# A windowed-attention stack on eight cores: q and k in two banks in turn, the output projection summed once per tile, feed-forward pieces over six slots

## What was changed

Six things are altered. (1) q and k go to two PSUM banks in turn, bank 0 and the bank that held the output projection's sum; the squares have two buffers, and PE projects unit n+1 in slot n, ScalarE squaring it there. (2) The output projection is summed in one run of eight matmuls per tile, into columns of the bank that also takes v and the transposed probabilities, so v's projection and the transposes of the next slot wait until DVE has read the sum; for tiles 0, 2 and 4 the run comes two slots later. (3) The rounding of each tile's input moves from DVE to ACT, the remainder from DVE to POOL. (4) The rotary tables take one DVE operation per tile instead of two, with a pre-rolled scale, and the epsilon is added by a small reduction. (5) The feed-forward stages are placed anew: normalization in the slot of the statistics, two of three up-projections one slot earlier, residual one slot after the down-projection. (6) Each engine's order within a slot is new; a one-column Gelu on ScalarE stands ahead of the squares in a chunk's second slot.

```diff
-WINDOW_SLOTS = (3, 2, 3, 2, 2)
-K_LAG, V_LAG, QT_LAG, S_LAG, MAX_LAG, EXP_LAG, PT_LAG, O_LAG, NORM_LAG, OT_LAG, Y_LAG, YW_LAG = (
-    1, 1, 2, 3, 4, 4, 5, 5, 6, 6, 6, 7)
-RAW_RING, V_RING, ROT_RING, NORM_RING, Q_RING, SCORE_RING, PROB_RING, PT_RING, O_RING = 3, 4, 3, 2, 2, 2, 2, 2, 2
+LATE_SUMS = (0, 2, 4)
+K_LAG, V_LAG, QT_LAG, S_LAG, MAX_LAG, EXP_LAG, PT_LAG, O_LAG, NORM_LAG, OT_LAG = (
+    1, 1, 2, 3, 4, 4, 5, 5, 6, 6)
+RAW_RING, V_RING, ROT_RING, NORM_RING, Q_RING, SCORE_RING, PROB_RING, PT_RING, O_RING, OT_RING = (
+    3, 4, 3, 2, 2, 2, 2, 2, 2, 2 * QUADS)
 STORE_TURNS = 2
+def sum_slot(g):
+    return (g + 1) * QUADS - 1 + OT_LAG + (2 if g % TILES in LATE_SUMS and g < DEPTH * TILES - 1 else 0)
+SUMMED_AT = {sum_slot(g): g for g in range(DEPTH * TILES)}
+def summed(n):
+    return sum(slot <= n for slot in SUMMED_AT)
 def chunk_slot(f):
     l, c = divmod(f, NCH)
-    return l * UL + (CHUNKS[c][-1] + 1) * QUADS - 1 + (Y_LAG if f == DEPTH * NCH - 1 else YW_LAG)
+    return sum_slot(l * TILES + CHUNKS[c][-1])
 CHUNK_AT = {chunk_slot(f): f for f in range(DEPTH * NCH)}
...
+        QK_PS, VP_PS, QT_PS, SO_PS, F_PS = (bank[0], bank[5]), bank[1], bank[2], bank[3:5], bank[6:8]
+        PT_PS, OT_PS, Y_PS = VP_PS[:, QC:2 * QC], QT_PS[:, 0:2 * P], VP_PS[:, 0:P]
         O_AT = 2 * GK
         both = pair[:].rearrange("p (g n) -> p g n", g=2)
         score_ps = both[:, :, 0:2 * GK].rearrange("p g (c k) -> p g c k", c=2)
         out_ps = both[:, :, O_AT:O_AT + VC].rearrange("p g (c d) -> p g c d", c=2)
-        END_PS = (QK_PS, VP_PS, QT_PS)
+        END_PS = (QK_PS[0], VP_PS, QT_PS)
...
                 dve.wait_ge(scales_in[l % 2], (l // 2 + 1) * 16)
-                dve.tensor_tensor(tables[:, l % 2, t, :, 0, :], rotary_sb[:, t, :, 0, :], scales[:, l % 2], ALU.mult)
-                dve.tensor_tensor(tables[:, l % 2, t, :, 1, :].rearrange("p s (a d) -> p s a d", a=2),
-                                  rotary_sb[:, t, :, 1, :].rearrange("p s (a d) -> p s a d", a=2),
-                                  scales[:, l % 2].rearrange("p s (a d) -> p s a d", a=2)[:, :, ::-1], ALU.mult).then_inc(tables_set, 1)
+                dve.tensor_tensor(tables[:, l % 2, t], rotary_sb[:, t], scales[:, l % 2], ALU.mult).then_inc(tables_set, 1)
...
-            def window(g, step):
-                l, t = divmod(g, TILES)
-                side = g % 2
-                columns = X[:, WIN + t * P:WIN + (t + 1) * P]
-                if step == 0:
-                    if l == 0:
-                        dve.wait_ge(a_x, 1 if t == 0 else 2)
-                    else:
-                        dve.wait_ge(x_ready, (l - 1) * NCH + chunk_of_tile(t) + 1)
-                    dve.wait_ge(x_seam, l + 1)
-                    wait(dve, proj_done, (g - 1) * QUADS)
-                    dve.tensor_copy(xw[:, side, 0], columns).then_inc(xw_high, 1)
-                else:
-                    dve.wait_ge(xw_high, g + 1)
-                    dve.tensor_tensor(xw[:, side, 1], columns, xw[:, side, 0], ALU.subtract).then_inc(xw_ready, 1)
+            def first_window():
+                columns = X[:, WIN:WIN + P]
+                dve.wait_ge(x_seam, 1)
+                dve.tensor_copy(xw[:, 0, 0], columns).then_inc(xw_high, 1)
+                dve.wait_ge(xw_high, 1)
+                dve.tensor_tensor(xw[:, 0, 1], columns, xw[:, 0, 0], ALU.subtract).then_inc(xw_ready, 1)
...
                 for i in range(tiles):
-                    last = dve.bn_aggr(fmv[:, i, :], fstat[:, i, :])
+                    last = dve.bn_aggr(fmv[:, i, 0:2], fstat[:, i, :])
                 last.then_inc(faggr_done, 1)
                 dve.wait_ge(faggr_done, f + 1)
-                dve.tensor_scalar(fvar[:, 0:tiles], fmv[:, 0:tiles, 1], EPS, None, ALU.add).then_inc(eps_done, 1)
+                dve.tensor_reduce(fvar[:, 0:tiles], fmv[:, 0:tiles, 1:3], AX.X, ALU.add).then_inc(eps_done, 1)
...
                     normalize_out(u)
                 if (u := unit(n, MAX_LAG)) is not None:
                     subtract_max(u)
-                if (u := unit(n, YW_LAG)) is not None and u % QUADS == QUADS - 1 and u < UNITS - 1:
-                    write_y(u)
-                if (f := chunk(n, 5)) is not None:
-                    residual(f)
-                if (f := chunk(n, 2)) is not None:
-                    shift_of(f)
+                if (f := chunk(n, 4)) is not None:
+                    gated(f, 2)
                 if (f := chunk(n, 1)) is not None:
                     stats(f)
                 if result(n, "stats") == 0:
                     result_stats(0)
-                next_window = n < UNITS - QUADS and j_now == (
-                    WINDOW_SLOTS[(n // QUADS + 1) % TILES] if n >= QUADS else QUADS - 1)
-                if (f := chunk(n, 4)) is not None:
-                    gated(f, 2)
                 if (u := unit(n, 0)) is not None:
                     rotate(u)
-                if (f := chunk(n, 5)) is not None and f % NCH == 0 and f // NCH < DEPTH - 1:
-                    dve.wait_ge(x_ready, f + 1)
-                    clear_seam()
-                if next_window:
-                    window(n // QUADS + 1, 0)
-                    window(n // QUADS + 1, 1)
                 if (u := unit(n, 0)) is not None:
                     sum_squares(u)
+                if (f := chunk(n, 1)) is not None:
+                    shift_of(f)
                 if (f := chunk(n, 3)) is not None:
                     gated(f, 0)
                     gated(f, 1)
-                if unit(n, Y_LAG) == UNITS - 1:
-                    write_y(UNITS - 1)
+                if (f := chunk(n, 5)) is not None:
+                    residual(f)
+                    if f % NCH == 0 and f // NCH < DEPTH - 1:
+                        dve.wait_ge(x_ready, f + 1)
+                        clear_seam()
+                if (g := SUMMED_AT.get(n)) is not None:
+                    write_y(g)
                 if n == RESULT_SLOTS["sum"][0]:
                     result_sum(0)
                 if n < UNITS:
...
+                    if n < UNITS - QUADS and n % QUADS == QUADS - 1:
+                        g = n // QUADS + 1
+                        c = WIN + g % TILES * P
+                        pool.wait_ge(xw_high, g + 1)
+                        pool.tensor_tensor(xw[:, g % 2, 1], X[:, c:c + P], xw[:, g % 2, 0], ALU.subtract).then_inc(xw_ready, 1)
                     pool.wait_ge(rot_done, u + 1)
                     pool.tensor_tensor(k_cos, k_cos, k_sin, ALU.add).then_inc(ksum_done, 1)
...
+                    if (f := chunk(n, 1)) is not None:
+                        tiles = chunk_columns(f)[1]
+                        pool.wait_ge(eps_done, f + 1)
+                        pool.tensor_tensor(frs[:, 0:tiles], fvar[:, 0:tiles], half_neg[:, 0:tiles],
+                                           ALU.pow).then_inc(frs_done, 1)
                     pool.wait_ge(rnorm_done, u + 1)
                     pool.wait_ge(ksum_done, u + 1)
...
-                    pool.wait_ge(y_written, u // QUADS + 1)
+                if (g := SUMMED_AT.get(n)) is not None and g % TILES == 0:
+                    pool.wait_ge(y_written, g + 1)
...
             def keep_oT(u):
                 act.wait_ge(oT_done, u + 1)
-                act.activation(oT[:, u % O_RING, :], OT_PS, ACT.Copy).then_inc(o_kept, 1)
+                wait(act, y_done, u // QUADS - 1)
+                act.activation(oT[:, u % OT_RING, :], OT_PS, ACT.Copy).then_inc(o_kept, 1)
...
             def take_squares(u):
                 act.wait_ge(proj_done, u + 1)
-                wait(act, ssq_done, u)
-                act.activation(square[:].rearrange("p h d -> p (h d)"), QK_PS, ACT.Square).then_inc(square_done, 1)
+                wait(act, ssq_done, u - 1)
+                act.activation(square[:, u % 2].rearrange("p h d -> p (h d)"), QK_PS[u % 2], ACT.Square).then_inc(square_done, 1)
...
+            def cast_window(g):
+                l, t = divmod(g, TILES)
+                if l == 0:
+                    act.wait_ge(a_x, 2)
+                else:
+                    act.wait_ge(x_ready, (l - 1) * NCH + chunk_of_tile(t) + 1)
+                act.wait_ge(x_seam, l + 1)
+                wait(act, proj_done, (g - 1) * QUADS)
+                act.activation(xw[:, g % 2, 0], X[:, WIN + t * P:WIN + (t + 1) * P], ACT.Copy).then_inc(xw_high, 1)
+            take_squares(0)
             for n in range(SLOTS):
-                late = n < UNITS and chunk(n, 4) is not None
-                if n == 3:
+                if n == QUADS - 1:
                     keep_input(1)
-                if (u := unit(n, 0)) is not None:
+                    cast_window(1)
+                if (u := unit(n, PT_LAG)) is not None:
+                    keep_pT(u)
+                if (u := unit(n, V_LAG)) is not None:
+                    keep_v(u)
+                if (u := unit(n, OT_LAG)) is not None:
+                    keep_oT(u)
+                if (f := chunk(n, 3)) is not None:
```

(175 more changed lines are left out.)

2 lines of the change are left out of this document (removed).

## What the kernel has to compute

```python
for i in range(6):                                    # DEPTH
    x = attn_layer(shift_tokens(x), Wqkv[i], q_scale[i], k_scale[i], Wo[i]) + x
    x = ffn_layer(shift_tokens(x), ln_g[i], ln_b[i], W1[i], b1[i], W2[i], b2[i]) + x

# attn_layer: 16 heads of 64, windows of 32 tokens that see themselves and the window before
q, k, v = split(x @ Wqkv)                             # 128 -> 3 x 1024
q = l2norm(q) * qs;  k = l2norm(k) * ksc
q = q * cos * scale + rotate_half(q) * sin * scale
k = k * cos / scale + rotate_half(k) * sin / scale
attn = softmax(masked(8 * q @ k.T));  out = (attn @ v) @ Wo   # 1024 -> 128

# ffn_layer
xn = layernorm(x) * g + bln
a, gate = split(xn @ W1 + b1)                         # 128 -> 2 x 341
return a * gelu(gate) @ W2 + b2
```

## Where the time went without the edit

| what | value |
|---|---|
| time, median of 3 (lowest to highest) | 681.91 us (678.72 to 693.24) |
| the profiled execution's own time | 680.49 us |
| its span, slowest core (all cores) | 678.4 us (671.7 to 678.4) |
| PE busy | 564.3 us (83%) |
| DVE busy | 561.3 us (83%) |
| POOL busy | 459.3 us (68%) |
| ACT busy | 408.2 us (60%) |
| mean granted TensorE clock, die 0 / die 1 | 0.959 / 0.960 |
| DVE, L605 and L606 (adding a tile's sum to the residual) | 8.2 and 8.9 us, 30 times each |
| DVE, L668 (sum of squares, 120 times) | 81.2 us, no idle time before it |
| ACT, L888 (squares of a unit, 120 times) | 71.6 us, 104.3 us idle before it, 97.6 of them on PE L1018 |
| PE, L1171 (output projection, 480 matmuls) | 74.0 us, 277 ns each |

### One profiled run, no edit

One profiled execution on the slowest core, in us unless ns is written; L12 is line 12 of the kernel. 1 busy time (PEld: TensorE's weight loads), 2 busy tenths in 40 slices (PEclk: granted clock), 3 DMA queues, 4 the chain that ended last, 5 costly groups with the idle time before them and its releaser, 6 DMA issues. The chain is left out here.

```text
span 678.4 us, 30278 instructions; the slowest of 8 cores (671.7 to 678.4 us)
## 1 busy us (share of the span) xinstructions
PE 564.3 (83%) x12120; PEld 453.6 (67%) x12120; DVE 561.3 (83%) x1677; ACT 408.2 (60%) x1041; POOL 459.3 (68%) x452
## 2 busy tenths in 40 slices
PE   5557998988988978988988988898988988998863
PEld 5335776776777766777766766676776776777642
DVE  3688998888898878898888896888888897898534
ACT  1325666666766656766666765666756656766531
POOL 1449987786777776777777785776767785776301
PEclk8859999999999999999999998999989999999985
DMA  6425664444364444464344463545355433352300
GB/s 190 132 69 128 139 137 97 110 89 122 80 153 111 110 75 111 92 164 111 98 105 94 101 152 73 105 93 106 78 126 104 90 80 79 71 117 74 89 1 20
DMA packets 67001, 69.10 MB, mean 102 GB/s; under 512 B 5424, under 2 KB 46640, under 8 KB 66864
## 3 DMA queue, kind: packets, MB, share of 16 engines
q1 hardware_dynamic: 66864, 67.17, 42.8%
HBM read 50.72 MB, written 16.44 MB: 99 GB/s over the span
## 5 line engine op out<-in xcount | busy, mean ns | idle before, releaser
L774 POOL TENSOR_TENSOR rnorm<-floored,half_neg 128x8 f32<-128x8 f32 x120 | 196.9, 1641 | 121.8 <-DVE floored L673 120.1
L1018 PE MATMUL bank<-wqk_hi,xw 128*128 128x512 f32 x240 | 110.5, 461 | 36.1 <-DVE rot_memory L663 19.0
L781 POOL TENSOR_TENSOR rot_memory<-rot_memory,rnorm 128x512 f32<-128x512 f32 x120 | 125.2, 1043 | 15.9
L888 ACT ACTIVATE square<-bank 128x512 f32<-128x512 f32 x120 | 71.6, 597 | 104.3 <-PE bank L1018 97.6
L654 DVE TENSOR_TENSOR rot_memory<-bank,tables 128x512 f32<-128x512 f32 x120 | 82.5, 687 | 38.5 <-ACT square L888 37.7
L777 POOL TENSOR_TENSOR rot_memory<-rot_memory 128x256 f32<-128x256 f32 x120 | 87.6, 730 | 0.0
L1149 PE MATMUL bank<-vs_memory,pT 64*32 64x65 f32 x3840 | 62.1, 223 | 28.7 <-ACT pT L876 25.4
L882 ACT ACTIVATE q_sb<-bank 128x256 f32<-128x256 f32 x120 | 45.7, 381 | 66.2 <-PE bank L1108 64.8
L1137 PE MATMUL bank<-k_sb,q_sb 64*32 64x64 f32 x3840 | 83.5, 237 | 2.0 <-issue 1.9
L1018 PEld LDWEIGHTS bank<-wqk_hi,xw 128*128 128x128 f32 x240 | 46.8, 195 | 52.2 <-issue 24.2
L668 DVE TENSOR_REDUCE sumsq<-square 128x8 f32<-128x512 f32 x120 | 81.2, 677 | 0.0
(11 more groups left out here) (111 smaller groups left out, 1249.0 us busy)
## 6 DMA issues: line engine op xcount, KB each, us to landing
vs_memory<-v_by_token SPq DMA_DIRECT2D x120, 260.0 KB, 4.4
v_by_token<-raw SPq DMA_DIRECT2D x240, 65.0 KB
wqk<-in_Wqk SPq DMA_DIRECT2D x24, 256.0 KB, 5.0
wv<-in_Wv SPq DMA_DIRECT2D x6, 512.0 KB, 5.7
wo<-in_Wo SPq DMA_DIRECT2D x6, 512.0 KB, 6.8
w<-in_W SPq DMA_DIRECT2D x6, 341.0 KB, 5.1
w<-in_W SPq DMA_DIRECT2D x6, 192.0 KB, 4.9
rotary_sb<-in_rotary SPq DMA_DIRECT2D x1, 640.0 KB, 7.4
```

The costliest lines, as they stand in the source:

```text
L774: pool.tensor_tensor(rnorm[:, u % NORM_RING, :], floored[:, r], half_neg[:, 0:2 * QH], ALU.pow).then_inc(rnorm_done, 1)
L781: pool.tensor_tensor(rot[:, r, 0], rot[:, r, 0], rnorm[:, u % NORM_RING, :, None].broadcast_to([P, 2 * QH, DH]), ALU.mult).then_inc(scaled ...
L888: act.activation(square[:].rearrange("p h d -> p (h d)"), QK_PS, ACT.Square).then_inc(square_done, 1)
L1018: last = pe.matmul(dst, xw[:, g % 2, part, :], w[:, l % 2, j].rearrange("p a n -> p (a n)"), start=(i == 0), stop=(i == 2))
```

## Measured

Change in run time: -3.4%.

Over four runs the changed kernel took a median of 658.5 us (657.69 to 659.01) beside 682.7 us before, a ratio of 0.9663 (95% interval 0.9618 to 0.9708): about 24 us faster. On a second chip the ratio was 0.9593 (0.9520 to 0.9665). The profiled execution took 657.69 us, with spans of 647.4 to 655.6 us and a granted clock of 0.957 to 0.965 on all cores, as before. In some executions the cores of one die ran at a lower granted clock and took longer; the ratios leave those out, the medians and ranges do not.

A forecast was written before the change was run, and what follows sets the result against it. PE and DVE, both nearly full, and their mutual waits set the slot, so DVE's 68 us pays only down to PE's work. PE regaining a third to a half of about 75 idle us gives 682 less 27, 655 us (634 to 682).

The forecast's parts named there:

- PE gets back a third to a half of its idle time: PE in the layers: idle about 75 us over 600 us, expected to recover a third to a half, losing no matmul.
- 27 us in the sum: Whole kernel: some 27 us off 682, with new waits at the shared bank already taken off, giving 655 us.
- the waits for transposed probabilities and for normalized outputs would stay: PE's waits for these two inputs were expected to remain, so only a third to a half of its idle time returns.
- Thirty microseconds of DVE work go: DVE: loses 19.4 us of window rounding and remainder, 5.6 of table operations, some 5 of the epsilon operation.
- That work is on the path: DVE in the layers: the 30 us of work removed was claimed to lie on the path that sets the time.
- The second bank ends the waits for squares and window: Second q and k bank: should end most of DVE's 37.7 us wait for squares and PE's 12.9 for the window.
- 68 us on DVE's side: DVE's side: its 30 us of removed work together with the waits for squares and window that the second bank ends.
- The feared stall of v's projection: PE at v's projection, behind DVE's last write: about 1.5 us in each of 30 tiles, part of a 60 us cost.
- The gain of 45 us: Gain that the slower case set against its 60 us cost, to reach 697 us.
- this slower end: v's projection stalls and eight matmuls delay scores and outputs 0.5 us: 697 us; slower by over 2% had chance 0.10.
- GpSimd and ScalarE have room: POOL (GpSimd) and ScalarE take about 12 and 10 us more work and have room for it.

## Afterwards

### Why the prediction was right, and which of its terms were not

The forecast was 655 us, between 634 and 682, and faster. The kernel took 658.5 us beside 682.7 (ratio 0.9663, 0.9618 to 0.9708).

**The main cause.** The kernel runs as slots in which PE (TensorE) and VectorE (DVE) hand work to each other in fixed orders, and both were nearly full. The change takes idle time of PE out of the slots that also hold feed-forward stages, sums or windows; a slot without them takes 3.66 us before and after. From the first unit's rotation to the last, the kernel took 593.8 us before and 569.4 after. PE was busy for 515.5 and 516.9 us of that and idle for 78.3 and 52.5, so the gain is PE's idle time. Between 60 and 600 us, three of PE's waits went: for the copied transposed probabilities (22.6 us to none), for the bank that DVE was still rotating (11.5 to none) and for the next tile's window (12.9 to 2.0). Part of that came back ahead of the transposes of the outputs, where PE waited 7.3 us for DVE before, and after waits 19.3 us for DVE and stands another 13.1 us with no cause that the profile shows.

No single part does it. With the feed-forward stages and their order put back, the kernel took 687.3 us, slightly above before (ratio 1.0070), an estimated 15 us of that from one slot that only the mixture has. With both the projection ahead and the windows' move undone it took 677.7 us (0.9954). With every sum in its first slot the ratio was 0.9810. Each is set against 657.2 us (0.9593) for the changed kernel on the same chip. By the differences of the ratios, times 682 us, the three undoings cost 33, 25 and 15 us, over 70 together where the whole gain is 28, so the parts depend on each other. Nor is the feed-forward part enough: in the kernel without the projection ahead and the windows' move it is still in, and that kernel is 3 us faster than before by its ratio.

**PE gets back a third to a half of its idle time: right in the share, half wrong in the reason.** That step carried the forecast. 25.8 of 78.3 us came back, 33%, beside 27 us in the sum. But the share was bounded by the reason that the waits for transposed probabilities and for normalized outputs would stay. The first, PE's largest, went from 22.6 us to none; the second grew from 7.3 to 19.3. With the feed-forward stages and their order put back, PE waited 11.3 us for transposed probabilities again, so the new order is at least part of why that wait went. Before those transposes PE also stands idle for 13.1 us with no cause in the profile. The wait that went unforeseen (22.6 us) and the idle time that grew (12.0 and 13.1) nearly cancel, so that the sum came so near is in part luck.

**Thirty microseconds of DVE work go: right in what was removed, wrong in the balance.** Windows, tables and epsilon shrank by 30.5 us in their rows. But the feed-forward shift grew from 2.7 to 7.6 us and the masking of the seam column from 0.9 to 3.6, and DVE's busy time, in which neighbouring instructions overlap, fell by 16.7 us only (561.3 to 544.6). The prediction did not ask what the moved operations would run beside.

**That work is on the path: too strong.** Put back on DVE alone, the window work (19.4 us by the rows of before) cost 5 to 10 us by the ratios and 1 to 3 us by the cores with a mean clock of 0.953 or more. Taking half of the sum of squares away, 29 us of DVE's busy time, left the kernel at 657.7 us. DVE turned the time into waits for the tile's sum (43.3 us between 60 and 600 us, beside 27.3 to 30.0 in the changed kernel).

**The second bank ends the waits for squares and window: right, and its worth was rightly held to PE's side.** DVE's wait for the squares fell from 37.7 to 11.5 us and PE's wait for the window from 12.9 to 2.0. With one bank and no projection ahead the first was 42.7 us between 60 and 600 us (33.2 before, 11.2 after), yet the kernel lost only 7 to 12 us, since DVE's wait for the sum fell from 27.3 to 13.1 us. Summed as 68 us on DVE's side these terms mean little: a wait removed at one hand-off reappears at the next. A term that the prediction did not name belongs here too: PE's wait for the rotation of the unit before in the same bank, 11.5 us between 60 and 600 us before and none after, of which 9.8 us came back with one bank.

**The missing term.** The sum priced neither the feed-forward stages' new places nor the held sums, the two parts whose single undoing cost much (33 and 15 us). The forecast came near because it was bounded by PE's idle time, whichever part would release it.

**The feared stall of v's projection did not come.** The transposes and v's projection share the bank with the sum, and it was feared that PE would stand still for 1.5 us in each of 30 tiles. In the trace of after PE's idle time before the 240 matmuls of v's projection is 0.0 us on the slowest core, and at most 1.6 us on any. The wait falls on DVE instead: 33.8 us before 30 writes of a sum. The gain of 45 us against which this slower end was set is not what the forecast's own sum gives (27 us), and nothing says where it comes from.

**GpSimd and ScalarE have room: right.** GpSimd's busy time grew by 11.2 us, beside the 12 that were predicted. ScalarE, for which 10 us were predicted, took 13.0 us of new operations by their rows, yet its busy time fell from 408.2 to 397.5 us, as more of its instructions overlap in the trace; its function tables were loaded 34 times before and after.

**PE does not set the time alone either.** With one of three passes of the projection left out, an estimated 29 to 35 us of PE's work, the cores with a mean clock of 0.953 or more gained 6 to 8 us (648.9 and 647.3 to 641.1).

**What stays open.** How much of the feed-forward part is the earlier Gelus, how much the exponentials no longer held back, and how much the one-column Gelu ahead of the squares: they were put back together, not one by one. The smaller tables, the epsilon's reduction and the output projection in one run of eight matmuls were never put back, and what they are worth is not shown.

### What to carry to other kernels

Where two engines in a software pipeline are both near full, bound a change by the idle time of the one whose work it leaves alone, and ask which of its waits will go; here 33% of 78 us came back, and the largest wait that went was one that had been expected to stay. Compare idle time over the same work, not over equal stretches of time. Measure the length of every slot first: the shortest (3.66 us here) shows the floor, and the long ones (7.48 us with every sum in its first slot, where the down-projection, a sum and the next chunk met) show which stages should be kept apart. Undo parts together as well as singly, since a part can be worth more when its companion is gone: by the ratios the projection ahead was worth 7 to 12 us with the windows moved and 15 us without, the windows' move 5 to 10 us with the projection ahead and 13 us without.

### What the runs showed of the hardware

Some small DVE operations lasted until the GpSimd operation beside them had ended. The timeline of the kernel after, POOL and DVE:

```profile
302.76 0.74 POOL L733 TENSOR_TENSOR wqk_lo<-wqk,wqk_hi 128x256 fp32r<-128x256 f32 x1
303.03 0.48 DVE L562 SCALAR_TENSOR_TENSOR fshift<-fmv,frs 128x2 f32<-128x2 f32 x1
...
416.43 1.42 POOL L733 TENSOR_TENSOR wqk_lo<-wqk,wqk_hi 128x256 fp32r<-128x256 f32 x2
417.18 0.69 DVE L532 TENSOR_TENSOR X<-X,seam 128x1 f32<-128x1 f32 x1
```

The shift of two columns ended at 303.51 us, the POOL operation at 303.50; the one-column masking ended at 417.87 us, the POOL operations at 417.85. In the kernel before, the shift took 149 to 160 ns each time and the masking 150 to 160; after, 9 of 18 shifts took 472 to 972 ns and 5 of 6 maskings 682 to 689, each ending within 0.02 us of the GpSimd operation, and the others, with no GpSimd operation beside them, took 148 to 161. The Trainium skill, "SBUF — State Buffer", section "Who interferes with whom", states that a DVE instruction with two SBUF inputs contends with a GpSimd instruction that reads SBUF, that the later one blocks until the first has finished, and that a reduction does not contend. The trace agrees: both slow operations read two SBUF tensors, and the reduction that adds the epsilon takes 155 to 159 ns each time, also inside the GpSimd addition of 730 ns that the scalar addition of two columns had lasted out before (600 to 668 ns). It does not agree for every GpSimd operation: in the kernel before, 16 of 18 shifts ran unhindered inside the 1.64 us of a power operation that also reads SBUF, and there the measurement decides. The timeline before, POOL and DVE:

```profile
106.39 1.64 POOL L774 TENSOR_TENSOR rnorm<-floored,half_neg 128x8 f32<-128x8 f32 x1
...
107.36 0.15 DVE L561 SCALAR_TENSOR_TENSOR fshift<-fmv,frs 128x2 f32<-128x2 f32 x1
```

A kernel with less work for PE did not run at a higher clock. With one projection pass left out the mean granted clock was 0.907 to 0.956 on 36 of 48 cores and 0.825 to 0.877 on the other 12, beside 0.920 to 0.970 on every core of the full kernel. Why is not shown. On one chip the cores of a kernel at 0.92 to 0.933 took 5 to 7 us longer than those of the same kernel at 0.953 or more (677.5 and 672.1 us for the kernel before, 660.9 and 654.2 with one bank).
